# Heads of q, k and v sent inside SBUF by 64 KB transfers, and a recurrence prepared from unscaled k and q

**Trace summary.** The page is one execution under the profiler, slowest core; times in us unless marked ns, Lnnn a source line. Parts: engine busy times, 40 slices in busy tenths (PEclk is TensorE's granted clock), DMA queues, the critical chain, the costliest instruction groups (busy, mean ns, idle before and its releaser), DMA issues. The chain is left out here.

```text
span 814.4 us, 15454 instructions
## 1 busy us (share of the span) xinstructions
PE 588.1 (72%) x5442; PEld 343.6 (42%) x5442; DVE 600.1 (74%) x2037; ACT 406.1 (50%) x855; POOL 262.0 (32%) x347
## 2 busy tenths in 40 slices
PE   2698510457888788897245799988999985999264
PEld 1246310335665566566113366664433331556112
DVE  6588589998899989762877468848288884453887
ACT  3515125445454545222164557646488872776154
POOL 6900001666675655210000200001299991002000
PEclk9989955669899989998558779989699995999655
DMA  3000762000000000000100000000000000000001
GB/s 77 0 1 0 233 182 56 0 15 14 14 1 15 14 14 2 14 14 0 53 0 0 1 4 4 4 4 1 0 1 1 1 0 1 2 2 2 1 0 52
DMA packets 36687, 16.28 MB, mean 20 GB/s; under 512 B 21570, under 2 KB 34434, under 8 KB 36226
## 3 DMA queue, kind: packets, MB, share of 16 engines
q1 hardware_dynamic: 36610, 15.29, 7.5%
HBM read 10.05 MB, written 5.24 MB: 19 GB/s over the span
## 5 line engine op out<-in xcount | busy, mean ns | idle before, releaser
L540 PE MATMUL ps<-bandmask,identb 128*128 128x256 bf16 (+1 forms) x864 | 144.7, 304 | 4.6 <-DVE r_minus_A L1048 4.6
L865 ACT ACTIVATE r_decayed<-r_hist,gb 128x64 f32<-128x64 f32 x256 | 75.2, 340 | 72.1 <-DVE r_hist L1033 70.2
L540 PEld LDWEIGHTS ps<-bandmask,identb 128*128 128x128 bf16 x864 | 87.3, 114 | 50.4 <-issue 33.5
L765 PE MATMUL ps<-ctrl_W,WT 128*128 128x16 f32 x254 | 48.6, 267 | 30.2 <-DVE ctrl_W L1042 28.3
L765 PEld LDWEIGHTS ps<-ctrl_W,WT 128*128 128x128 f32 x254 | 43.5, 203 | 60.9 <-DVE ctrl_W L1042 54.6
L899 ACT ACTIVATE ctrl_W<-ps 128x16 f32<-128x16 f32 x128 | 23.4, 183 | 73.0 <-PE ps L765 58.0
L2029 DVE TENSOR_REDUCE tops<-ps 128x8 f32<-128x1024 f32 x32 | 39.2, 1225 | 18.2 <-PE ps L1915 18.2
L2008 POOL TENSOR_TENSOR t_halves<-t_e 128x512 f32<-128x512 f32 x32 | 40.8, 1276 | 30.4 <-ACT t_e L1979 29.9
L1033 DVE TENSOR_TENSOR r_hist<-r_decayed,ps 128x64 f32<-128x64 f32 x256 | 46.1, 215 | 5.2 <-ACT r_decayed L865 3.5
L1019 DVE TENSOR_TENSOR r_prod<-r_hist,ps 128x72 f32<-128x72 f32 x256 | 46.3, 222 | 0.4
L1024 DVE TENSOR_REDUCE ps<-r_prod 128x8 f32<-128x72 f32 x256 | 46.5, 227 | 0.0
(11 more groups left out here) (419 smaller groups left out, 1391.2 us busy)
## 6 DMA issues: line engine op xcount, KB each, us to landing
qkv_dram<-f_qkv SPq DMA_DIRECT2D x3, 1024.0 KB, 6.4
heads_k<-qkv_dram SPq DMA_DIRECT2D x1, 1024.0 KB, 7.9
heads_v<-qkv_dram SPq DMA_DIRECT2D x1, 1024.0 KB, 9.8
heads_q<-qkv_dram SPq DMA_DIRECT2D x1, 1024.0 KB, 5.1
o_dram<-heads_q SPq DMA_DIRECT2D x8, 128.0 KB, 1.7
r_oT<-o_dram SPq DMA_DIRECT2D x8, 128.0 KB, 2.8
out_dram<-x_res SPq DMA_DIRECT2D x4, 256.0 KB, 2.4
xnT<-in_L_ffn_w_dram SPq DMA_DIRECT2D x2, 256.0 KB, 3.5
```

Source lines behind the costliest of these rows:

```text
L540: nc.tensor.matmul(out, K.identb[:, :], K.bandmask[:, 0:out.shape[-1] // S, :].rearrange("p a k -> p (a k)"), start=start, stop=True, skip ...
L765: nc.tensor.matmul(step_cols(n), K.wt["L0_xattn_A"], gs[:, n % 2, :], start=False, stop=True, skip_group_check=True).then_inc(s["fed"], 1)
L865: nc.scalar.activation(decayed[:, h, :, :], hist[:, t, h, :, 0:HD], ACT.Copy, scale=gam[:, h, t:t + 1]).then_inc(s["decayed"], 1)
```

**Timings so far.**

| what | us |
|---|---|
| time before, median of 3 runs (lowest, highest) | 811.32 (810.12, 814.31) |
| profiled execution: its time, its span | 816.37, 814.4 |
| ScalarE squares k (start, duration); it had waited for the load of heads_k | 98.07, 1.91 |
| VectorE folds the squares of k (start, end) | 100.02, 102.43 |
| VectorE's reciprocal of 128x256 | 1.72 |
| VectorE's two products of 128x1024 for the v column of hist, together | 3.62 |
| first step of the recurrence (copy of kbt on VectorE, start) | 118.03 |
| VectorE in the loop: reciprocal and scaling of r_rq | 1.74, 0.29 |
| TensorE: 32 matmuls of the decay and beta columns (L367), later the chain of four taps and one swap of a chunk (L350, L355) | 3.66; 4.3 |
| GpSimd ends its fifth doubling of cosT and sinT | 23.67 |
| VectorE busy in 92.0 to 118.0 and in 118.0 to 144.4 | 16.57, 26.19 |
| SyncE ends its last issue in the front's block | 92.27 |
| SyncE issues 64 KB loads of weights, twelve starts in a row from, to | 103.04, 108.32 (0.48 apart) |
| transfers f_qkv to qkv_dram, 1024 KB each, median from issue to landing | 6.4 |

**Reference program.**

```python
p20_read = _p20_scan(hidden, p20_decay_log, p20_theta)      # complex rotation with decay, over time
normed_p20 = _rmsnorm(p20_read, vnorm_scale)
p20_q, p20_k, p20_v = jnp.split(normed_p20 @ p20c_W, 3, axis=-1)
ctrl = hidden @ ctrl_W + ctrl_b                             # q, k, v, decay, beta, gate
q_in = _causal_dwconv_silu(q_in, qconv_w)                   # four taps; the same for k and v
queries = (q_in + ramp * p20_q).reshape(b, s, H, HD)        # H = 16 heads of HD = 8
...
scale = q.shape[-1] ** (-0.5)
q = _l2norm(q)                                              # x * rsqrt(sum(x*x) + 1e-6)
k = _l2norm(k)
def step(state, inp):                                       # 128 steps, one after the other
    state = state * jnp.exp(g_t)[..., None, None]
    v_err = (v_t - jnp.einsum('bhkv,bhk->bhv', state, k_t)) * b_t[..., None]
    state = state + jnp.einsum('bhk,bhv->bhkv', k_t, v_err)
    o_t = jnp.einsum('bhkv,bhk->bhv', state, q_t) * scale
...
normed_reads = _rmsnorm(reads, mnorm_scale).reshape(b, s, d)
fused = jnp.concatenate([normed_reads, normed_p20], axis=-1)
return jax.nn.sigmoid(gate_in) * (fused @ out_W + out_b)
```

**Modification.** The tiles of q, k, v go straight from the front's SBUF tiles to the heads' tiles, in 16 transfers of 64 KB for each tensor (one a sequence), sent in the order k, v, q as chunks get ready; the block's end waits for k and v. Queries are no longer normalized ahead: their sum of squares enters as the epsilon of the norm of the reads (`q_eps`), the queries are read in the layout they came in, and `out_W` is multiplied by the square root of HD. The keys stay unscaled too: the factor 1/(k.k) goes into kbt and its square root into the v column; VectorE builds both for the first 32 steps only (HEAD), GpSimd for the other 96; ScalarE makes kt. In the front the last two of seven doublings of the rotation tables move from GpSimd to VectorE ahead of `conv(0)`, the decay, beta and gate matmuls move ahead of the taps of v, the sigmoid of the gate reads PSUM, and the taps of q (`conv(1)`) are spread over later waits. In the loop, the copies of x, of the weights and of the context move some steps later. The diff, cut to its core:

```diff
-def load_heads(K, sp, i):
-
-    sp.wait_ge(K.stored[i], 16)
-    sp.dma_start(K.heads[i][:, :, :, :].rearrange("p h c t -> p (h c t)"),
-                 K.qkv_dram[i].rearrange("b (hh c) t -> (b hh) (c t)", c=2 * HD)).then_inc(K.loaded[i], 16)
+def send_heads(K, sp, i, b, src):
+
+    sp.dma_start(K.heads[i][b * H // 2:(b + 1) * H // 2, :, :, :].rearrange("p h c t -> p (h c t)"),
+                 src[:, b, :]).then_inc(K.loaded[i], 16)
...
+        POOL_DOUBLINGS = (S // 4).bit_length() - 1
...
                 for n, i in enumerate(STORE):
-                    if n == 2:
-                        load_heads(K, sp, 0)
-                    sp.wait_ge(s["qkv_ready"], NC * (n + 1))
-                    sp.dma_start(K.qkv_dram[i].rearrange("b c t -> c b t"), qkv[i][:, :, :]).then_inc(K.stored[i], 16)
+                    for b in range(B):
+                        if b % BC == 0:
+                            sp.wait_ge(s["qkv_ready"], NC * n + b // BC + 1)
+                        send_heads(K, sp, i, b, qkv[i])
+                for i in (0, 2):
+                    sp.wait_ge(K.loaded[i], HEADS_SENT)
...
-                while m < S:
+                while m < S // 4:
...
+                pe.wait_ge(s["ctrl_in"], 3 * NC)
+                for b in range(B):
+                    last = nc.tensor.matmul(K.bank[0][:, b * 2 * H:(b + 1) * 2 * H], K.xnT[:, b * S:(b + 1) * S],
+                                            K.ctrl_W[:, 3 * D:3 * D + 2 * H], start=True, stop=True)
+                last.then_inc(s["tail_mm"], 1)
+                for c in range(NC):
+
+                    if c == NC - 1:
+                        pe.wait_ge(s["tail_in"], 1)
+                    nc.tensor.matmul(K.bank[(c + 1) % NC][:, :], K.ctrl_W[:, 3 * D + 2 * H:3 * D + TAIL],
+                                     K.xnT[:, c * CT:(c + 1) * CT], start=True, stop=True).then_inc(s["gate_mm"], 1)
                 pe.wait_ge(s["diag"], KCONV)
                 for c in range(NC):
 
-                    pe.wait_ge(s["ctrl_in"], 2 * NC + c + 1)
+                    pe.wait_ge(s["gate_sig"], NC if c == 0 else c)
...
+                    act.wait_ge(s["gate_mm"], c + 1)
+                    nc.scalar.activation(K.gT[:, :, c * BC:(c + 1) * BC].rearrange("p t b -> p b t"), bank3((c + 1) % NC), ACT.Sigmoid,
+                                         bias=C["gate_b"]).then_inc(s["gate_sig"], 1)
+                act.wait_ge(s["tail_in"], 1)
+                nc.scalar.activation(gb_tok[:, :, :, :].rearrange("p k b h -> p b k h"), K.tail[:, :, 0:2 * H].rearrange(
+                    "p b (k h) -> p b k h", k=2), ACT.Sigmoid).then_inc(s["tail_sig"], 1)
+                act.wait_ge(s["conv"], 4)
+                nc.scalar.activation(qkv[0][:, :, :], qkv[0][:, :, :], ACT.Silu).then_inc(s["silu_in"], 1)
...
+                dve.wait_ge(s["loops"], 2 + 11 * POOL_DOUBLINGS)
+                for m in (S // 4, S // 2):
+                    v.add(V.tensor_scalar(m1[:, 0:m], sinT[:, 0:m], C["sin"], None, ALU.mult))
+                    v.add(V.tensor_scalar(m2[:, 0:m], cosT[:, 0:m], C["sin"], None, ALU.mult))
+                    v.add(V.tensor_tensor(out=C["sin2"], in0=C["sin"], in1=C["sin"], op=ALU.mult))
+                    v.add(V.tensor_tensor(out=C["angle_k"], in0=C["sin"], in1=C["cos"], op=ALU.mult))
+                    v.link(V.tensor_tensor(out=C["cos2"], in0=C["cos"], in1=C["cos"], op=ALU.mult))
+                    v.add(V.scalar_tensor_tensor(cosT[:, m:2 * m], cosT[:, 0:m], C["cos"], m1[:, 0:m], ALU.mult, ALU.subtract))
+                    v.link(V.scalar_tensor_tensor(sinT[:, m:2 * m], sinT[:, 0:m], C["cos"], m2[:, 0:m], ALU.mult, ALU.add))
+                    v.add(V.tensor_tensor(out=C["sin"], in0=C["angle_k"], in1=C["angle_k"], op=ALU.add))
+                    v.link(V.tensor_tensor(out=C["cos"], in0=C["cos2"], in1=C["sin2"], op=ALU.subtract))
+                v.link(V.tensor_scalar(sinT[:, :], sinT[:, :], C["sign"], None, ALU.mult))
                 conv(0)
-
-                dve.wait_ge(s["tables"], 1)
+                dve.wait_ge(s["tail_mm"], 1)
+                V.tensor_tensor(out=K.tail[:, :, :], in0=K.bank[0][:, :].rearrange("p (b c) -> p b c", c=2 * H),
+                                in1=K.tail_b[:, :].unsqueeze(1).to_broadcast([P, B, 2 * H]), op=ALU.add).then_inc(s["tail_in"], 1)
...
                 for c in range(NC):
                     xc = K.xnT[:, c * CT:(c + 1) * CT].rearrange("p (b t) -> p b t", t=S)
                     dve.wait_ge(L["ready"], c + 1)
@@ -490,21 +510,17 @@
                                          data1=flat, initial=0.0, op0=ALU.mult, op1=ALU.add).then_inc(s["scanned"], 1)
                 dve.wait_ge(s["scanned"], NC)
                 for c in range(NC):
+                    if c >= 2:
+                        conv(1, (c - 2,))
...
-                conv(1)
-                dve.wait_ge(s["tail_mm"], 1)
-                V.tensor_tensor(out=K.tail[:, :, :], in0=K.bank[0][:, :].rearrange("p (b c) -> p b c", c=2 * H),
-                                in1=K.tail_b[:, :].unsqueeze(1).to_broadcast([P, B, 2 * H]), op=ALU.add).then_inc(s["tail_in"], 1)
-                for c in range(NC):
-                    dve.wait_ge(s["gate_mm"], c + 1)
-                    V.tensor_scalar(K.gT[:, :, c * BC:(c + 1) * BC].rearrange("p t b -> p b t"), bank3((c + 1) % NC), C["gate_b"], None,
-                                    ALU.add).then_inc(s["gate_in"], 1)
+                conv(1, (2,))
                 dve.wait_ge(s["ms_std"], 1)
                 V.reciprocal(msr[:, 1, :], msr[:, 0, :]).then_inc(s["rs_ready"], 1)
+                conv(1, (3,))
...
+        o = K.q_src[:, :, :].rearrange("p b t -> p (b t)").rearrange("p (n h c t) -> p n h c t", n=NCH, h=2, c=HD)
...
-            return qt[:, c0:c0 + n, h, :].unsqueeze(2).to_broadcast([P, n, HD, HD])
+            return q[:, h, :, c0:c0 + n].rearrange("p c t -> p t c").unsqueeze(2).to_broadcast([P, n, HD, HD])
...
-                load_heads(K, sp, 2)
-                load_heads(K, sp, 1)
...
+                pool.wait_ge(s["k_scaled"], 7)
+                for h in range(2):
+                    g.tensor_tensor(out=kbt[:, HEAD:S, h, 0:HD].rearrange("p t c -> p c t"), in0=k[:, h, :, HEAD:S],
+                                    in1=gbt[:, h, HEAD:S].unsqueeze(1).to_broadcast([P, HD, S - HEAD]),
+                                    op=ALU.mult).then_inc(s["k_rest"], 1)
+                for h in range(2):
+                    g.tensor_tensor(out=hist[:, HEAD:S, h, :, HD].rearrange("p t c -> p c t"), in0=vv[:, h, :, HEAD:S],
+                                    in1=rk[:, h, HEAD:S].unsqueeze(1).to_broadcast([P, HD, S - HEAD]),
+                                    op=ALU.mult).then_inc(s["k_rest"], 1)
...
-                        g.tensor_scalar(ms[:, :, :], ms[:, :, :], 1.0 / HD, 1e-6, ALU.mult, ALU.add).then_inc(s["mean_sq"], 1)
+                        g.tensor_tensor(out=ms[:, :, :], in0=ms[:, :, :], in1=q_eps[:, :, c * CH:(c + 1) * CH],
+                                        op=ALU.add).then_inc(s["mean_sq"], 1)
...
+                act.wait_ge(K.loaded[0], HEADS_SENT)
                 nc.scalar.activation(sq[:, :, :, :], k[:, :, :, :], ACT.Square).then_inc(s["k_sq"], 1)
-                act.wait_ge(s["k_squares"], 1)
-                nc.scalar.activation(rk[:, :, :], rk[:, :, :], ACT.Sqrt, bias=K.eps5[:, 1:2]).then_inc(s["k_std"], 1)
+                nc.scalar.activation(by_head(kt[:, :, :, :]), k[:, :, :, :], ACT.Copy).then_inc(s["k_turned"], 1)
+                act.wait_ge(s["k_inverse"], 1)
+                nc.scalar.activation(rk[:, :, :], rk2[:, :, :], ACT.Sqrt).then_inc(s["k_root"], 1)
...
-                    if t == 8:
-                        act.wait_ge(s["q_squares"], 1)
-                        nc.scalar.activation(rq[:, :, :], rq[:, :, :], ACT.Sqrt, bias=K.eps5[:, 1:2]).then_inc(s["q_std"], 1)
-                    if 1 <= t <= NC:
-
-                        c = t - 1
-                        act.wait_ge(s["k_scaled"], 8)
+                    if 10 <= t < 10 + NC:
+
+                        c = t - 10
+                        act.wait_ge(s["k_rest"], 4)
...
-                fold(sq, s["k_fold"], rk, s["k_squares"])
-                dve.wait_ge(K.loaded[2], 16)
+                fold(sq, s["k_fold"], rk2, s["k_squares"])
+                dve.wait_ge(s["k_squares"], 1)
+                V.tensor_scalar(rk2[:, :, :], rk2[:, :, :], 1e-6, None, ALU.add).then_inc(s["k_eps"], 1)
+                dve.wait_ge(s["k_eps"], 1)
+                V.reciprocal(rk2[:, :, :], rk2[:, :, :]).then_inc(s["k_inverse"], 1)
+                dve.wait_ge(s["k_inverse"], 1)
+                pre.link(V.tensor_tensor(out=gbt[:, :, :], in0=gbt[:, :, :], in1=rk2[:, :, :], op=ALU.mult))
+                pre.add(V.tensor_tensor(out=by_head(kbt[:, 0:HEAD, :, 0:HD]), in0=k[:, :, :, 0:HEAD], in1=heads(gbt[:, :, 0:HEAD]),
+                                        op=ALU.mult))
```

(96 more changed lines are left out.)

**After the run.** Run time went up by 2.5%.

| what | before | after |
|---|---|---|
| time, median (lowest, highest), us | 810.72 (809.44, 814.31), 4 runs | 828.71 (827.59, 832.93), 4 runs |
| profiled execution: its time, its span, us | 816.37, 814.4 | 828.72, 827.0 |
| first step of the recurrence (copy of kbt, VectorE), us | 118.0 | 128.7 |
| last product gate x state of the loop (VectorE), us | 382.3 | 396.7 |

The change made the kernel slower: ratio 1.0253, 95% interval 1.0206 to 1.0300; the medians of the table are 18.0 us apart, a ratio of 1.022. The profiled execution of before took 5.7 us more than its median, so the two spans are only 12.6 us apart: the first step comes 10.7 us later, the loop takes 3.7 us more (268.0 in place of 264.3), and the part behind it, whose code is the same, 1.8 us less (430.3 in place of 432.1).

A forecast was written before the change was run, and what follows sets the result against it. One chain was taken to bound the time: VectorE's front, k's way through DRAM, k's preparation, VectorE's serial steps. Steps starting 10.2 us earlier plus 5.3 in the loop gave 15.5, from 811.3 to 796 us, range 785 to 807.

The forecast's parts named there:

- The front: VectorE before k: loses 3.77 us of additions and a 4.61 us wait, gains doublings and a matmul wait; k 7.6 us earlier.
- The issues: SyncE's 48 issues of 64 KB: 0.475 us each, 22.8 us in all, SyncE leaving the block near 97.5.
- The pace of the transfers: The 64 KB transfers behind SyncE's issues: 0.4 us each, as 6.4 us for 1 MB implies.
- strongest way to slower: 64 KB transfers writing only eight partitions: at 1 us each ending at 122, steps near 132, time 820; slower 0.08.
- The preparation: From ScalarE's square of k near 98.5 to the first step near 107.8 in place of 118.0, with products leaving VectorE.
- The loop: VectorE's recurrence steps: reciprocal, its scaling and the 3.60 of r_qt go, against 0.3 for q_eps; 5.3 us less.

**Why the prediction was wrong.**

I forecast 796 us, between 785 and 807, and a faster kernel at 0.86. It took 828.7 where the kernel before took 810.7, and was slower.

The main cause of the outcome is the pace of the transfers. Each 64 KB transfer writes 8 rows of 8 KB into 8 neighbouring partitions, and they drain at 1.08 us each, at 61 GB/s. The queue fills, and SyncE, which must issue all 48 before the block can end, is held until 118.4 us. The last 6.9 us of that are issues of q, for which the block's end does not wait: v had landed at 111.5. The recurrence, whose k had been ready near 77 us, starts its preparation at 119.3. With the destination rows four partitions apart and nothing else changed the kernel took 812.2 us, 16.5 less; with the way through DRAM put back alone (three stores and three loads of 1 MB) it took 796.4, 32.3 less.

Point by point:

- The front. I expected that VectorE would lose a wait for the tables and four additions, gain a wait for 32 small matmuls, and have k about 7.6 us earlier, from about 74.5 on. VectorE began k 8.0 us earlier, at 73.66 us, and the first issue of k came at 74.44. Right.
- The issues. I took 0.475 us an issue from loads out of DRAM, 22.8 us for 48, and let SyncE leave at 97.5. This is the first step that failed. An issue of an SBUF to SBUF transfer costs 0.64 to 0.65 us even where nothing holds it back: with the destination over all 128 partitions 48 of them took 30.8 us. That is 8 us of SyncE's 20.9 us of delay.
- The pace of the transfers. The sum took it as hidden under the issues, since 1 MB had landed in 6.4 us. This is the step that failed most: SyncE left at 118.4 in place of 97.5, and 12.5 us of that went away when only the partitions were changed. The 6.4 us were those of a transfer from all 128 partitions to DRAM. The prediction had named this very risk as its strongest way to slower, at 1 us a transfer with an end at 122 us and a time of 820, and gave all slower outcomes together 8 chances in 100. Even that sum came out 9 us too low, though the steps started 3 us earlier than it says: it takes the loop as 5.3 us shorter. No row of the kernel before had a transfer to few partitions in it, so nothing bore out such confidence: an unmeasured shape of transfer on the path deserved a chance of a third or more.
- The preparation. I expected 9.3 us from the square of k to the first step, where it had been 19.96. It measured 9.4. Right.
- The loop. I expected 5.3 us less on VectorE, since q is not scaled there. Where q landed in time (destination rows four partitions apart) the first 16 steps did get 5.3 us shorter, 21.1 in place of 26.4; in the changed kernel, where q came late, they took 23.1. But steps 17 and later, which I took as unchanged, took 189.6 us in place of 184.3. This step failed too: I counted what VectorE lost and took GpSimd, which was off the path, as unchanged, though the diff made it read q with 512 bytes between values. Its product of the states with q went from 1240 to 1624 ns on average, and VectorE's small product of gate and state, whose code is the same, from 211 to 254 ns: those that met a GpSimd product ended only when it had ended. When the kernel by way of DRAM read a packed tile of the same size in place of q, it took 786.7 us in place of 796.4.

The pace and the loop are misses of one kind. The new layout saved instructions and moved the price into access patterns: of the DMA's writes and of GpSimd's reads. That the kernel by way of DRAM came to 796.4, next to the number forecast, is chance: its steps start at 98.2, 9.6 us before the 107.8 that I gave the sends, and steps 17 and later take 9.5 us more than before the change (193.8 in place of 184.3).

The rule of ports in the Trainium skill, page SBUF — State Buffer, section Door 1: The DMA port swizzle, puts 8 neighbouring partitions on two ports of sixteen, and partitions 0, 4, ... 28 on eight. From its 435 GB/s over 16 ports, two ports give an estimate of 54 GB/s or 1.2 us for 64 KB. The traces agree with the direction, no limit was seen with rows four apart, but not with the size: 61 GB/s and 1.08 us with neighbours, 12% more than the estimate. The Trainium skill, page DMA: Bandwidth & Descriptors, section Why a DMA increments its semaphore by 16 and not by 1, has a rule by which a transfer whose outer dimensions are 8 and 128 runs on 8 DMA engines, each with an update of its own, while the issuing sequencer writes the rest of the 16. The trace has nine updates for each transfer, with neighbours and with rows four apart, and sixteen over 128 partitions, which agrees; and as only the neighbours were slow, this was not the limit here.

**What to carry to other kernels.**

A transfer is priced by its destination too: eight neighbouring partitions took 1.08 us for 64 KB, where the same bytes spread over more distant ones kept up with the issues, 0.65 us each. Many small transfers also pay for each issue (0.64 us here inside SBUF), and whatever waits for the end of a block waits for all of them, also for those whose data nobody needs yet; three round trips of 1 MB through DRAM beat 48 direct sends by 32 us. When a preparation step that packs a tile is dropped, price the reads of every engine that used the packed tile, also of one that seems to have slack: here GpSimd's strided reads ate all that VectorE saved (from the first step to the last gate product 264.3 us before, and 264.3 in the changed kernel with rows four partitions apart).

**What the runs showed of the hardware.**

- The same 64 KB, in the same pieces and inside SBUF: 1.08 us to 8 neighbouring partitions; at most 0.65 us, the pace of the issue, to 8 partitions four apart; at most 0.64 us to 128.
- An issue costs SyncE 0.475 us for a 64 KB load from DRAM and 0.64 us for 64 KB from SBUF to SBUF.
- A VectorE product of 128x16 with both inputs in SBUF took 166 to 177 ns alone. If it began during a GpSimd product of 128x512 it ended some 30 ns after that product, after up to 1333 ns.
- A GpSimd product of 128x512 took 1196 ns (median) with packed second operand, 1552 with one read in steps of 512 bytes: 30% more. For custom kernels on GpSimd the Trainium skill, page GPSIMD Engine Reference, section Performance pitfalls for Q7 kernels, gives about 50% for reads in steps above 8 bytes; the direction agrees, the measured size is smaller.
